# Sent half attended in one piece, and statistics placed between the mask half and the second max pass

### What does this kernel compute?

```
q, k, v = (x @ Wq), (x @ Wk), (x @ Wv)           # each (4096, 2 heads, 64)
scores = einsum('nhd,mhd->hnm', q * 64**-0.5, k)
scores = where(adj > 0, scores, -9e15)           # adj is 4096 x 4096
attn = softmax(scores, axis=-1)
sat = einsum('hnm,mhd->nhd', attn, v).reshape(4096, 128)
out = concatenate([sat[:2048] @ weightr, sat[2048:] @ weightd]) + bias
out = layernorm(x + leaky_relu(out, 0.01))
```

### Which lines change?

On VectorE, `statistics` of a head-0 slot (one bn_stats of 128 x 128) moves from behind the third max pass (`take(2)`) to ahead of the second (`take(1)`), behind the mask half. On TensorE, `attend_sent` does its 16 blocks in one go ahead of the score quarter `ahead(3)`; before, 8 blocks stood ahead of it and 8 behind it.

```diff
                     if h == 1:
                         invert_sums(tile, r)
+                    elif not first:
+                        statistics(tile - 2, r)
                     take(1)
                     take(2)
-                    if h == 0 and not first:
-                        statistics(tile - 2, r)
-                    elif h == 1 and not (first and r == 0):
+                    if h == 1 and not (first and r == 0):
                         slope(tile - 1)
                     lower_turn(2 * unit + 1, 2 * k + 1)
...
-            def attend_sent(unit, h, tile, half):
-                if half == 0:
-                    pe.wait_ge(sent[h], 16 * (tile + 1))
-                for b in range(half * HBLOCKS // 2, (half + 1) * HBLOCKS // 2):
+            def attend_sent(unit, h, tile):
+                pe.wait_ge(sent[h], 16 * (tile + 1))
+                for b in range(HBLOCKS):
                     last = weigh(h, HBLOCKS + b, dt_parts[:, h, 0, b, :], dt_parts[:, h, 1, b, :], False,
                                  b == HBLOCKS - 1)
-                if half == 1:
-                    last.then_inc(attended_send, 1)
+                last.then_inc(attended_send, 1)
...
                     if begun:
-                        attend_sent(unit - 1, 1 - h, tile - 1 + h, 0)
+                        attend_sent(unit - 1, 1 - h, tile - 1 + h)
                     ahead(3)
-                    if begun:
-                        attend_sent(unit - 1, 1 - h, tile - 1 + h, 1)
                     if not (last and k >= 1):
                         score(g + WIDE, 0, 1 - h, tile + 1 + h, ORDER[0])
...
-            attend_sent(UNITS - 1, 1, TILES - 1, 0)
-            attend_sent(UNITS - 1, 1, TILES - 1, 1)
+            attend_sent(UNITS - 1, 1, TILES - 1)
```

### What does the profiler show before the change?

How to read it: one execution, slowest core, us unless ns; L and a number is a source line. 1 busy time by engine, 2 the same in 40 slices (tenths; PEclk the granted TensorE clock), 3 DMA queues, 4 the chain that set the end, 5 groups by cost and what they waited for, 6 DMA issues and landing times.

```text
span 623.0 us, 18266 instructions
## 1 busy us (share of the span) xinstructions
PE 582.8 (94%) x6530; PEld 434.2 (70%) x6530; DVE 554.7 (89%) x1022; ACT 463.9 (74%) x599; POOL 453.5 (73%) x294
## 2 busy tenths in 40 slices
PE   6987999999999999999999999999999999999973
PEld 4454777777776777777777777777777777777763
DVE  4798999999999999999999999999999999999942
ACT  4556778787777787777777787878787877878771
POOL 1026877788778877787778777887788777877771
PEclk9998999999999999999999999999999999999998
DMA  7999999999999999999999999999999999999762
GB/s 183 210 216 210 178 185 172 191 190 186 193 171 181 178 193 177 180 188 182 187 173 182 178 192 175 180 186 190 181 172 181 189 182 175 189 184 186 124 126 58
DMA packets 285249, 111.39 MB, mean 179 GB/s; under 512 B 266800, under 2 KB 275760, under 8 KB 284720
## 3 DMA queue, kind: packets, MB, share of 16 engines
q1 hardware_dynamic: 276448, 77.61, 65.5%
q0 software_dynamic: 8784, 33.56, 34.1%
HBM read 69.73 MB, written 2.10 MB: 115 GB/s over the span
## 4 chain that ended last, share of the span: by engine, by line
PE 47%; DVE 18%; issue 16%; DMA 9%; ACT 4%; POOL 3%; DVEq 2%; SPq 1%; POOLq 0%; ACTq 0%
PE ps L665 19%; PE ps L675 9%; DVE rows L499 9%; PE ps L681 8%; DMA dt_parts<-d_parts 4%; PE ps L682 4%; DVE p_lo L510 3%; DVE mask L486 3%; POOL d_parts L307 3%; DMA q_lo<-dt_parts 2%; PE ps L710 2%; ACT rows L391 2%; DMA mask<-in_adj_dram 1%; DMA x_rows<-in_x_dram 1%; DVE active L525 1%
## 5 line engine op out<-in xcount | busy, mean ns | idle before, releaser
L499 DVE CUSTOM_DVE_ANT_0 rows<-ps,mask 128x1024 f32<-128x1024 f32 x256 | 307.1, 1218 | 32.7 <-PE ps L675 17.6
L391 ACT ACTIVATE rows<-rows,shift,exp_scale 128x2048 f32<-128x2048 f32 x128 | 268.5, 2098 | 0.0
L307 POOL TENSOR_TENSOR d_parts<-rows,d_parts 128x2048 f16<-128x2048 f32 x64 | 262.2, 4097 | 1.8
L302 POOL CAST d_parts<-rows 128x2048 f16<-128x2048 f32 x64 | 121.2, 1894 | 121.9 <-ACT rows L391 107.7
L397 ACT CAST p_hi<-ps 128x1024 f16<-128x1024 f32 x128 | 128.4, 1003 | 55.5 <-PE ps L675 55.4
L665 PE MATMUL ps<-k_split,q_hi 128*128 128x512 f16 x512 | 153.3, 381 | 15.1 <-DVE maxes L499 14.9
L510 DVE TENSOR_TENSOR p_lo<-ps,p_hi 128x1024 f16<-128x1024 f32 x128 | 155.7, 1217 | 8.0 <-ACT p_hi L397 7.9
L665 PE MATMUL ps<-k_split,q_lo 128*128 128x512 f16 x512 | 152.7, 380 | 0.0
L675 PEld LDWEIGHTS ps<-ident,rows 128*128 128x128 f32 x1024 | 113.7, 141 | 45.2 <-DVE p_lo L510 21.4
L675 PE MATMUL ps<-ident,rows 128*128 128x128 f32 x1024 | 136.6, 277 | 6.7 <-ACT rows L391 3.7
L681 PE MATMUL ps<-v_split,dt_parts 128*128 128x128 f16 x1024 | 103.8, 220 | 1.4 <-DMA dt_parts<-d_parts 1.4
(11 more groups left out here) (65 smaller groups left out, 411.6 us busy)
## 6 DMA issues: line engine op xcount, KB each, us to landing
x_cols<-in_adj_dram POOLq DMA_DIRECT2D x58, 512.0 KB, 6.8
mask<-in_adj_dram POOLq DMA_DIRECT2D x3, 1024.0 KB, 8.8
x_rows<-in_x_dram SPq DMA_DIRECT2D x4, 512.0 KB, 5.8
out_dram<-normed SPq DMA_DIRECT2D x32, 64.0 KB, 5.9
q_hi<-dt_parts SPq DMA_DIRECT2D x4, 256.0 KB, 11.7
q_lo<-dt_parts SPq DMA_DIRECT2D x4, 256.0 KB, 13.8
dt_parts<-d_parts SPq DMA_TRANSPOSE x64, 8.6
q_hi<-dt_parts SPq DMA_DIRECT2D x4, 192.0 KB, 5.2
```

The lines of the kernel that those rows point to most:

```text
L302: nc.gpsimd.tensor_copy(d_parts[:, h, 0, :], rows[:, h, SEND_COLS]).then_inc(send_hi_ready, 1)
L307: nc.gpsimd.tensor_tensor(d_parts[:, h, 1, :], rows[:, h, SEND_COLS], d_parts[:, h, 0, :], ALU.subtract)\
L391: nc.scalar.activation(rows[:, h, c], rows[:, h, c], ACT.Exp, bias=shift[:, h:h + 1], scale=exp_scale[:, :], accum_out=sums[:, par, h, par ...
L499: nc.vector.tensor_tensor_reduce(out=rows[:, h, c], in0=wide_scores(par), in1=mask[:, tile_par, c], scale=1.0, scalar=2 * MASKED, op0=ALU. ...
```

### What were the times without the change?

| | |
|---|---|
| time, median of 3 runs | 626.91 us (624.42 to 627.44) |
| the profiled execution's own time | 624.86 us |
| its span | 623.0 us |
| granted TensorE clock, mean | 0.994 |
| TensorE (PE) busy | 582.8 us (94%) |
| VectorE (DVE) busy | 554.7 us (89%) |
| ScalarE (ACT) busy | 463.9 us (74%) |
| GpSimd (POOL) busy | 453.5 us (73%) |
| chain that ended last | PE 47%, DVE 18%, issue 16%, DMA 9%, ACT 4%, POOL 3% |

### Faster or slower?

Faster: a run takes 0.64% less time than it did.

The kernel takes 621.9 us (median of 19 runs, 620.19 to 625.86) against 626.09 us before (median of 19, 624.21 to 631.25); the ratio of the fast runs is 0.9936, 95% interval 0.9919 to 0.9953. The profiled execution took 622.41 us with a span of 619.9 us; the one before had 624.86 and 623.0 us.

A forecast was written before the change was run, and what follows sets the result against it. The prediction took TensorE as nearly full, with holes in head-0 slots where VectorE is late. 0.21 us for each of 30 slots gave 6.3 us, less 1 us; it forecast 621.5 us, 617.5 to 626.0 in 8 cases of 10.

The forecast's parts named there:

- The price and the place: VectorE, head-0 slots: statistics cost 0.21 us before the low part; moved into the 0.36 us gap they should fit (0.29 us).
- The reason given for that gap: VectorE, head-0 slots: idle 0.36 us between mask half and second max pass, because that pass reads the mask just written.
- TensorE can use that only if its own work ahead of the transposes is done: Head-0 slots: the low part coming 0.21 us earlier helps only if TensorE's work ahead of the transposes is done.
- Neither half of the change brings much alone: Head-0 slots: moving the statistics and attending the sent half in one go need each other for the 0.21 us per slot.
- The count: 0.21 us for each of 30 head-0 slots with statistics, 6.3 us in sum, less 1 us.
- The feared loss in head-1 slots: Third-quarter scores start 0.7 us later, leaving the last max pass almost no margin; delay up to 0.1 us takes back part.

### Why the time came out as forecast, and the reason did not

**The main cause.** The kernel became 4 us faster because one VectorE operation, the statistics (0.29 us long), moved out of VectorE's unbroken sequence into a gap of that same engine. With this move alone the kernel took 622.1 us against 626.3 us (ratio 0.9931, interval 0.9897 to 0.9965), as much as with the whole change (0.9936, interval 0.9919 to 0.9953). The loop over a pair of tiles went from 35.28 to 34.89 us, 0.20 us for each of its two head-0 slots. With the statistics done in the gap and again in the old place the pair was back at 35.27 us.

**The price and the place were right inside the loop.** The prediction took 0.21 us for the statistics in the old place and nothing in the 0.36 us between the mask half and the second max pass. In the trace after, that pass starts 1.05 us behind the start of the mask half as before, and the low part 0.21 us sooner behind the pass.

**The reason given for that gap does not hold.** The prediction had VectorE idle there "because that pass reads the mask just written". The same two operations stand, with the same wait for the mask, in the last pair, which is written out behind the loop. VectorE's timeline of the kernel before, there:

```profile
580.84 0.68 DVE L486 TENSOR_SCALAR mask<-x_cols 128x2048 bf16<-128x2048 bf16 x1
581.56 1.23 DVE L499 CUSTOM_DVE_ANT_0 rows<-ps,mask 128x1024 f32<-128x1024 f32 x1
```

Only 0.04 us lie between them. What differs in the program is the form of the waits: in the loop the pass has, behind its wait for the mask, further waits for values that are kept in registers, and outside the loop these values are constants. So most of the gap goes with the looped form. Which wait takes how much of it is not shown.

**The step that failed** is the one on what sets the loop: "TensorE can use that only if its own work ahead of the transposes is done", and from it "Neither half of the change brings much alone". The prediction took TensorE, nearly full and without a hole in head-1 slots, for the engine that has to be served. One half brought all of the gain that the times resolve, and the other none. The sent half in one go, alone, gave 626.4 us against 626.3 us (ratio 1.0004, interval 0.9976 to 1.0031) and a pair of 35.28 us, as before; it moved TensorE's hole from before the third quarter to before the next quarter and the transposes. With the statistics moved and 960 of TensorE's matmuls taken away (10.7 us less TensorE work in 350 us) the pair stayed at 34.89 us, and TensorE waited for VectorE's max passes for 12.1 us in that stretch in place of 6.5 us. So TensorE, at 94% busy, does not set the length of the loop; VectorE, at 89%, does. These shares are of the whole span: between 200 and 550 us, with the statistics moved, TensorE was busy for 343.46 and VectorE for 331.03 of 350 us (98% and 95%). ScalarE and GpSimd were not relieved in any run. None of VectorE's idle times in that stretch is booked to one of them; with fewer matmuls the transposes ahead of the third slot waited 0.2 us for ScalarE, so a part of the 0.32 us that VectorE idles there can still be ScalarE's.

**How the profile could have told it.** First, the distances along one engine. In six of the kernels the first max pass of the third slot of a pair came 0.47 to 0.49 us behind VectorE's own reduction of the maxima, while its distance from the start of the transposes that it is booked as waiting for went from 1.33 us (statistics move alone) over 1.40 us (before, whole change) to 1.43 us (960 matmuls taken away). The first fits an engine that follows its own sequence, the second fits a wait less well. These are differences of hundredths of a microsecond, so this is a hint; the kernel with fewer matmuls is the test. Second, the same booking, "DVE rows <- PE ps", stayed at about 11 us in 350 us when the 960 matmuls were taken away (11.0 us with them, 10.8 us without). Third, the chain that ended last gave TensorE 47% before, 12% after, 28% with the statistics move alone, and 82% with the sent half in one go in head-0 slots only, four kernels whose loops differ by at most 0.4 us in 35; between engines this near to each other its shares tell little.

The Trainium skill, page "Perfetto Trace Analysis", section "Identifying the Most-Contended Engine", says that the busy share of matmuls is no good measure of how near TensorE is to its limit, while for VectorE the occupancy is a fair one. The kernel with 960 matmuls fewer agrees: TensorE fell from 343.46 to 332.79 us busy in 350 us with no change of the pair.

**The count, and the luck in it.** The prediction was 621.5 us, and 621.9 us was measured. It multiplied 0.21 us by 30 slots to 6.3 us and took 1 us off, from a time before of 626.91 us (three runs). The gain forecast was thus 5.4 us; the measured one is 4.2 us, from 626.09 us (19 runs). The two numbers lie so near because the starting value was 0.8 us high while the gain was 1.2 us too large. That the number came out although one half of the change was idle is luck as well: the change held the half that pays. Slots were counted that have no gap: before, VectorE idles for 0.27 to 0.37 us behind the mask half in the 26 head-0 slots of the loop; of the four slots outside it that have statistics, three show 0.03 to 0.04 us, and the last has no mask half. Over the 13 pairs of the steady part (between the 7th and the 59th reduction of a unit's maxima) the statistics move alone brought 4.79 us, 0.37 us for each, and the whole change 4.03 us in one profile and 4.43 us in the other.

**The feared loss in head-1 slots** is real but small. The scores of the third quarter, delayed behind 16 blocks, leave the last max pass so little margin that it starts 1.22 to 1.27 us behind their first matmuls, where it had 1.79 to 1.95 us. A pair costs 34.93 to 34.94 us in place of 34.89, and in the last pair that pass waits. VectorE's timeline after, in the head-1 slot of the last pair:

```profile
589.55 0.28 DVE L525 TENSOR_TENSOR active<-ps,sloped 128x128 f32<-128x128 f32 x1
590.15 1.23 DVE L499 CUSTOM_DVE_ANT_0 rows<-ps,mask 128x1024 f32<-128x1024 f32 x1 [0.31 <-PE ps L665]
```

The same with the statistics move alone:

```profile
589.04 0.28 DVE L525 TENSOR_TENSOR active<-ps,sloped 128x128 f32<-128x128 f32 x1
589.24 1.22 DVE L499 CUSTOM_DVE_ANT_0 rows<-ps,mask 128x1024 f32<-128x1024 f32 x1
```

All three profiles in which head-1 slots do the sent half in one go have an end (behind the 59th reduction) of 71.25 to 71.37 us, the other five 70.81 to 71.03 us. Together with the loop that is about 0.9 us (13 pairs at 0.04, and 0.4 at the end). The times do not resolve it: with one go kept to the head-0 slots the kernel took 621.2 us, the whole change on the same chip 621.4 us. The start (up to the 7th reduction) varied from 92.85 to 94.30 us over all profiles, by 0.6 us even between two profiles of the whole change, so its 0.52 us loss in the first profile is not put down to the change. Whether the order on TensorE is worth anything in another kernel stays open; here it brought nothing.

### What carries over to other kernels?

When two engines are both near full, ask which one's own sequence keeps its distances from slot to slot; a small operation is free only in a gap of that engine. Fill a gap in which the engine idles behind its own last result with an operation that needs no such result, and count only the places where the trace shows the gap: here the looped slots had it and the written-out ones did not. When a change has two parts, price each on its own before saying that they need one another: here one part was the whole gain, and the other moved a hole.

### What did the runs show of the hardware?

The idle time that a profile names after a semaphore need not be a wait for it. VectorE's 0.76 us before the first max pass of a pair, booked to TensorE's transposes, was 0.76 us in the middle of the loop in every kernel, also where TensorE had 10.7 us less to do in 350 us. It stands at the loop's branch and behind waits for values in registers. The same pass in the third slot of a pair, without the branch, has 0.32 to 0.34 us, and the first one of the last pair, written out behind the loop, has 0.18 to 0.28 us.

In the loop, the max pass that waits for the mask half just written started 0.36 us (first slot of a pair) or 0.27 us (third slot) after that one's end. Outside the loop it started 0.04 us after it, and most other operations, also max passes behind them, start about 0.08 us before the reported end of their predecessor. The Trainium skill, page "VectorE: DVE Perf Modes", section "The DRAIN you can't avoid", reports for eight copies that a semaphore after each costs nothing extra. This trace comes near to that outside the loop, where waiting for the mask costs about 0.12 us (from 0.08 us before to 0.04 us after the end), and differs in the loop, with 0.44 us in the first slot. With the gap filled by an operation that does not depend on the mask, one that had taken 0.21 us elsewhere, the pass still started 1.05 us behind the start of the mask half.
